# A conditioned residual layer's second matrix product as 2x2 blocks with seven block products in place of eight

### Which function is being tuned?

```python
# layer 0, per sample; its session picks the weights (128 x 256 and 256 x 128)
h = gelu(W_sess[id].T @ (x * channel_mask) + b_sess[id])
x = x + (W2.T @ h + b2) * length_mask
# layer 1: W 2048x2048, 8 experts of rank 16, the best two by logits
base = x @ W.T
logits = x @ Wr.T + 5.0 * onehot(language_id)
gates = softmax over the top two logits, scattered to 8 experts
lora = einsum(x @ A.T (128 columns), gates, B)
out = x + base + 2.0 * lora
```

### What was edited?

Layer 1 is cut into 2x2 blocks: the left matrix has two samples by 1024 columns in a block (A11 to A22), the right one 1024 by 1024 (B11 to B22). From group 1 on seven block products are made, over the left blocks A11, A12, A22 and the sums S1 to S4, and the right blocks B11, B21, B22 and the differences T1 to T4. Group 0 makes the usual eight, while GpSimd computes T1 to T4 (17 builds) and SyncE stores them to DRAM. GpSimd also makes S1 to S4 in each later group. Products that enter several outputs stay in their PSUM banks as running totals, and at nine stage ends a group all four banks are copied (ScalarE) or added (VectorE) into SBUF areas, which are stored from there.

The four samples' left operand is no longer split once: each of the 28 left slices of a group (32 in group 0; two samples by 256 columns) is split where it is used. In groups 0 and 1 every right tile is split in place (136 and 120 tiles); from group 2 on the even tiles are loaded back split, and the odd 60 are loaded raw and split each time. The 136 side columns are matmuls of their own, 192 a group. The turn of x takes two quads at once, in 16 instructions of 32x256 in place of 32 of 32x128. The preamble runs 8 quads; the other 8 of group 0 run inside group 0, with the 16 of group 1. `act_hi` is made on ScalarE alone outside the preamble.

The core of the diff ("..." marks what is left out):

```diff
-PASSES = CHUNKS + 1
-WIDTH = [HALF + SIDE] + [CHUNK] * (CHUNKS - 1) + [HALF]
-FIRST_COLUMN = [DIM - CHUNK] + [c * CHUNK for c in range(CHUNKS - 1)] + [DIM - HALF]
...
+PAIR = GROUP // 2
...
+W_SLOTS = 8
 RAW_SLOTS = 4
+X_SLOTS = 4
+KPAIRS = KH // 2
+AHEAD = 6
+SP_AHEAD = 7
+FIRST_QUADS = 2 * CHUNKS
...
+B11, B12, B22, B21 = 0, 1, 2, 3
+T1, T3, T2, T4 = 0, 1, 2, 3
+SIDE0, SIDE1, SIDE_DIFF = 0, KH, 2 * KH
+FIRST_STAGES = [
+    ("A11", "B", B11, SIDE0, True), ("A12", "B", B21, SIDE1, False),
+    ("A11", "B", B12, None, True), ("A12", "B", B22, None, False), "L12", "L11",
+    ("A21", "B", B11, SIDE0, True), ("A22", "B", B21, SIDE1, False),
+    ("A21", "B", B12, None, True), ("A22", "B", B22, None, False), "L22", "L21",
+]
+STAGES = [
+    ("A12", "B", B21, SIDE1, True), ("A11", "B", B11, SIDE0, True), ("S2", "T", T2, None, False),
+    ("S1", "T", T1, SIDE0, False), ("S4", "B", B22, None, False), "L12", "L11",
+    ("A22", "T", T4, SIDE_DIFF, True), ("S3", "T", T3, None, True), "L22", "L21-L22",
...
+LOW_RANK = {"L12": (0, "bt", 2, False), "L11": (0, "bt", 0, True), "L22": (1, "bt", 2, False),
+            "L21": (1, "bt", 0, True), "L21-L22": (1, "diff", 0, False)}
...
+def tiles_of(stages):
+    out = []
+    for stage in stages:
+        if isinstance(stage, str):
+            half, source, first, starts = LOW_RANK[stage]
+            out += [("gated", half, source, first + j, 0, j, None, starts, True) for j in range(2)]
+            continue
+        left, source, quarter, side, starts = stage
+        for pair in range(KPAIRS):
+            for j in range(2):
+                for k in (2 * pair, 2 * pair + 1):
+                    out.append((left, None, source, quarter, k, j, side, starts and k == 0, k == KH - 1))
+    return out
+FIRST_TILES = tiles_of(FIRST_STAGES)
...
+FIRST_ENDS = [(31, "act", "c11", "copy"), (65, "act", "c12", "copy"), (67, "ve", "c11", "add"),
+              (99, "act", "c21", "copy"), (133, "act", "c22", "copy"), (135, "ve", "c21", "add")]
+ENDS = [(15, "act", "c11", "copy"), (31, "ve", "c11", "add"), (47, "act", "c21", "copy"), (63, "act", "c22", "copy"),
+        (81, "act", "c12", "copy"), (83, "ve", "c11", "add"), (99, "ve", "c21", "add"), (117, "ve", "c22", "add"),
+        (119, "ve", "c21", "add")]
...
+def quad_step(q):
+    return int(4 + 5.4 * (q - FIRST_QUADS)) if q < 27 else 111 + 5 * (q - 27)
+def next_quad_step(q):
+    return int(6 + 7.2 * q)
...
+        def is_split(g, n):
+            return known(g, 0) or known(g, 1) or n % 2 == 1
...
+        area = {"c12": 0, "c22": 1, "c21": 2, "c11": 3}
...
+        right_sums = nc.dram_tensor("right_sums", (2 * KH, P, 4, CHUNK), F32, kind="Internal").ap()
...
+        right_kept = nc.dram_tensor("right_kept", (N // 2, P, 2, CHUNK), F32, kind="Internal").ap()
...
+                for step, (to, whole, part_) in enumerate(((T1, B12, B11), (T3, B22, B12), (T2, B22, T1), (T4, B21, T2))):
+                    if to in (T2, T4):
+                        pool.wait_ge(build_step, done + step - 1 if to == T2 else done + step)
+                    one = nc.gpsimd.tensor_tensor(built[:, i % 2, to], built[:, i % 2, whole], built[:, i % 2, part_],
+                                                  ALU.subtract)
+                    one.then_inc(build_ready if to == T4 else build_step, 1)
...
+            def s3(g, pair):
...
+                nc.gpsimd.tensor_tensor(quarter_of("S3", pair), quarter_of("A11", pair), quarter_of("A21", pair),
+                                        ALU.subtract).then_inc(s3_ready, 1)
...
+            def s1(g, pair):
...
+                nc.gpsimd.tensor_tensor(quarter_of("S1", pair), quarter_of("A21", pair), quarter_of("A22", pair),
+                                        ALU.add).then_inc(s1_ready, 1)
...
+            def s2(g, pair):
+                if pair > 0:
+                    pool.wait_ge(left_ready, slice_no(g, 2 * KPAIRS + pair - 1) + 1)
+                    pool.wait_ge(s4_ready, KPAIRS * (g - 1) + pair)
+                pool.wait_ge(s3_ready, KPAIRS * (g - 1) + pair + 1)
+                nc.gpsimd.tensor_tensor(quarter_of("S2", pair), quarter_of("A22", pair), quarter_of("S3", pair),
+                                        ALU.subtract).then_inc(s2_ready, 1)
...
+            def s4(g, pair):
+                pool.wait_ge(s2_ready, KPAIRS * (g - 1) + pair + 1)
+                nc.gpsimd.tensor_tensor(quarter_of("S4", pair), quarter_of("A12", pair), quarter_of("S2", pair),
+                                        ALU.subtract).then_inc(s4_ready, 1)
...
+            def left_heads(g, m):
...
+                nc.scalar.copy(left[:, m % X_SLOTS, 0], quarter_of(name, pair)).then_inc(left_hi_ready, 1)
...
+            def evict(g, i, j):
+                _, _, name, _ = ends(g)[i]
+                for t in range(PAIR):
+                    wait_bank(sc, g, i, t, j)
+                    if j == 0 and t == 0 and not known(g, 0) and all(e[2] != name for e in ends(g)[:i]):
+                        sc.wait_ge(stored[name], PAIR * DMA * g)
+                    nc.scalar.copy(acc[:, area[name], t, j * CHUNK:(j + 1) * CHUNK], bank(t, j)[:]
...
+                source = row_of(q)[i * BLOCK:(i + 1) * BLOCK, at:at + 2 * CHUNK].rearrange("p (a n) -> p a n", n=P)
+                for j in range(0, P, BLOCK):
+                    to = x1t[j:j + BLOCK, c, at:at + 2 * CHUNK].rearrange("p (a n) -> p a n", n=P)
+                    turned = nc.vector.transpose(to[:, :, i * BLOCK:(i + 1) * BLOCK], source[:, :, j:j + BLOCK])
...
+                before = [e for e in range(i) if ends(g)[e][2] == name][-1]
+                for t in range(PAIR):
+                    wait_bank(ve, g, i, t, j)
+                    wait_evicted(ve, g, before, t, j)
+                    to = acc[:, area[name], t, j * CHUNK:(j + 1) * CHUNK]
+                    nc.vector.tensor_tensor(to, to, bank(t, j)[:], ALU.add).then_inc(ve_evicted, 1)
...
+                for t in range(PAIR):
+                    last = product(side_ps[:, t * SIDE:(t + 1) * SIDE], left[:, m % X_SLOTS, 0, t, k % 2 * P:k % 2 * P + P],
+                                   left[:, m % X_SLOTS, 1, t, k % 2 * P:k % 2 * P + P], side[:, 0, side_tile + k],
+                                   side[:, 1, side_tile + k], begins and t == 0,
+                                   ends_here and t == PAIR - 1)
+                if ends_here:
...
+            def tile(g, n):
...
+                for m, (_, _, start) in enumerate(slices(g)):
+                    if start == n:
+                        pe.wait_ge(left_ready, slice_no(g, m) + 1)
+                if side_tile is not None and j == 1:
+                    side_products(g, n, k)
+                if name == "gated":
+                    pe.wait_ge(gated_lo_ready, 2 * g + half + 1)
+                if is_split(g, n):
+                    pe.wait_ge(w_lo_ready, split_no(g, n) + 1)
+                else:
+                    pe.wait_ge(right_loaded[n % W_SLOTS // 2], DMA * right_loads(g, n))
+                begun = max(i for i in range(n + 1) if tiles(g)[i][5] == j and tiles(g)[i][7])
...
+                for t in range(PAIR):
+                    wait_read(g, n, t, j)
+                    last = product(bank(t, j)[:], *left_of(g, n, t), right[:, n % W_SLOTS, 0], right[:, n % W_SLOTS, 1],
+                                   starts, is_end, resumed)
+                    if t == 0 and is_end:
                         last.then_inc(main_ready, 1)
+                last.then_inc(w_used, 1)
...
+            pe.wait_ge(first_copied, FIRST_QUADS)
+            body(0)
+            body(1)
+            with pe.Fori(2, GROUPS - 1) as g:
+                body(g)
+            body(GROUPS - 1)
```

More of the change, by code:

```diff
@@ L153, in build @@
         act_ready = sem("act_ready")
[L154 to L155 removed]
+        act_hi_ready = [sem(f"act_hi{h}_ready") for h in range(HALVES)]
         act_lo_ready = sem("act_lo_ready")
@@ L235, in row_of @@
[L235 to L261, removed]
+        block = ctx.enter_context(nc.Block())
+        def known(g, value):
+            return isinstance(g, int) and g == value
@@ new lines, in right_loads, with is_diagonal, diag_no @@
+        def right_loads(g, n):
+            return N // W_SLOTS * (g - 2) + n // W_SLOTS + 1
+        def is_diagonal(g, n):
+            left_, half, source, quarter, k, j, *_ = tiles(g)[n]
+            return source == "B" and quarter in (B11, B22) and k // (CHUNK // P) == j and is_split(g, n)
+        def diag_no(g, n):
+            before = sum(is_diagonal(g, i) for i in range(n))
+            if known(g, 0):
+                return before
+            first = sum(is_diagonal(0, i) for i in range(N_FIRST))
+            if known(g, 1):
+                return first + before
+            return (first + sum(is_diagonal(1, i) for i in range(N))
+                    + sum(is_diagonal(2, i) for i in range(N)) * (g - 2) + before)
@@ new lines, in ahead, with bank, ends, last_tile_of @@
+        def ahead(g, n):
```

(202 more changed lines are left out.)

1057 lines of the change are left out of this document (530 added, 527 removed).

### What did one profiled run look like?

The page is one execution under the profiler, slowest core; times in us unless marked ns, Lnnn a source line. Parts: engine busy times, 40 slices in busy tenths (PEclk is TensorE's granted clock), DMA queues, the critical chain, the costliest instruction groups (busy, mean ns, idle before and its releaser), DMA issues.

```text
span 2037.8 us, 28409 instructions
## 1 busy us (share of the span) xinstructions
PE 1988.0 (98%) x9696; PEld 1704.9 (84%) x9696; DVE 1123.9 (55%) x2766; ACT 614.8 (30%) x1058; POOL 440.4 (22%) x346
## 2 busy tenths in 40 slices
PE   6799999999999999999999999999999999999999
PEld 4698888888888888988889888898888988889888
DVE  7878776665646555465554655546565466561000
ACT  5644434322232222332223322232223322231000
POOL 4412213211132111322114212132112321121000
PEclk9999999999999999999999999999999999999999
DMA  3376767655475553755537555375553755547663
GB/s 118 99 253 248 273 231 240 218 171 190 136 219 198 190 171 126 243 194 186 190 108 240 190 198 190 117 235 184 194 194 119 238 174 194 187 145 242 205 208 124
DMA packets 167029, 386.14 MB, mean 189 GB/s; under 512 B 15186, under 2 KB 89042, under 8 KB 163794
## 3 DMA queue, kind: packets, MB, share of 16 engines
q1 hardware_dynamic: 166866, 384.12, 57.0%
HBM read 314.72 MB, written 69.34 MB: 188 GB/s over the span
## 4 chain that ended last, share of the span: by engine, by line
PE 94%; DVE 3%; issue 1%; ACT 0%; DMA 0%; SPq 0%; POOL 0%; ACTq 0%; POOLq 0%; DVEq 0%
PE main_ps L789 26%; PE main_ps L788 26%; PE main_ps L787 26%; PE delta_ps L788 3%; PE delta_ps L787 3%; PE hidden_ps L788 3%; PE delta_ps L789 3%; PE hidden_ps L787 3%; PE hidden_ps L789 3%; DVE act_lo L586 1%; DVE masked L620 1%; DVE act_hi L608 1%; DVE x1t_lo L586 0%; DVE x1t L645 0%; DVE w_split L586 0%
## 5 line engine op out<-in xcount | busy, mean ns | idle before, releaser
L787 PE MATMUL main_ps<-w_split,x1t_hi 128*128 128x512 f32 (+2 forms) x2560 | 921.9, 360 | 18.1 <-issue 10.4
L789 PE MATMUL main_ps<-w_split,x1t_lo 128*128 128x512 f32 (+2 forms) x2560 | 924.2, 361 | 0.0
L788 PE MATMUL main_ps<-w_split,x1t_hi 128*128 128x512 f32 (+2 forms) x2560 | 921.8, 360 | 0.0
L645 DVE STREAM_TRANSPOSE x1t<-rows 32x128 f32<-32x128 f32 x1792 | 541.6, 302 | 30.7 <-POOL rows L427 7.1
L787 PEld LDWEIGHTS main_ps<-w_split,x1t_hi 128*128 128x128 f32 x2560 | 486.4, 190 | 84.6 <-issue 11.2
L788 PEld LDWEIGHTS main_ps<-w_split,x1t_hi 128*128 128x128 f32 x2560 | 486.1, 190 | 65.0
L789 PEld LDWEIGHTS main_ps<-w_split,x1t_lo 128*128 128x128 f32 x2560 | 485.9, 190 | 60.4
L427 POOL TENSOR_TENSOR rows<-rows,masked 128x512 f32<-128x512 f32 x120 | 160.4, 1336 | 714.3 <-DVE masked L620 714.3
L478 ACT ACTIVATE act<-hidden_ps,sess_raw 128x512 f32<-128x512 f32 x256 | 174.9, 689 | 422.9 <-PE hidden_ps L789 406.9
L420 POOL TENSOR_TENSOR x_lo<-rows,x_hi 128x512 fp32r<-128x512 f32 x120 | 159.9, 1332 | 626.4 <-ACT x_hi L470 626.4
L608 DVE CAST act_hi<-act 128x512 fp32r<-128x512 f32 x128 | 62.3, 486 | 417.3 <-ACT act L478 412.8
(11 more groups left out here) (75 smaller groups left out, 1134.3 us busy)
## 6 DMA issues: line engine op xcount, KB each, us to landing
w_split<-split_kept SPq DMA_DIRECT2D x336, 512.0 KB, 3.3
w_split<-split_kept SPq DMA_DIRECT2D x112, 392.0 KB, 4.2
out<-staged SPq DMA_DIRECT2D x128, 256.0 KB, 5.3
w_split<-split_kept SPq DMA_DIRECT2D x112, 256.0 KB, 3.0
split_kept<-w_split SPq DMA_DIRECT2D x48, 512.0 KB, 2.9
rows<-x SPq DMA_DIRECT2D x22, 1024.0 KB, 7.2
w_raw<-w_mid SPq DMA_DIRECT2D x24, 512.0 KB, 4.4
bt_raw<-bt SPq DMA_DIRECT2D x32, 256.0 KB, 4.9
```

Of the source, the lines that this page charges most:

```text
L645: turned = nc.vector.transpose(to[:, :, i:i + BLOCK], source[:, :, j:j + BLOCK])
L787: nc.tensor.matmul(out_, left_hi, right_hi, start=start, stop=False)
L788: nc.tensor.matmul(out_, left_hi, right_lo, start=False, stop=False)
L789: return nc.tensor.matmul(out_, left_lo, right_hi, start=False, stop=stop)
```

### How long did it take before?

| | |
|---|---|
| time, median of 3 executions | 2036.73 us (2035.75 to 2038.28) |
| the profiled execution: time, span of its instructions | 2039.66 us, 2037.8 us |
| TensorE (PE) busy | 1988.0 us, 98%, 9696 matmuls |
| VectorE (DVE) busy | 1123.9 us, 55% |
| ScalarE (ACT) busy | 614.8 us, 30% |
| GpSimd (POOL) busy | 440.4 us, 22% |
| DMA | 386.14 MB, mean 189 GB/s, 57% of 16 engines' span |
| mean granted clock of TensorE | 0.993 |

### What happened to the run time?

Run time went up by 3.6%.

The changed kernel takes 2109.68 us (median of 4 executions, 2105.74 to 2111.87) against 2036.6 us: a ratio of 1.0355, 95% interval 1.0342 to 1.0367, so 73 us slower.

A forecast was written before the change was run, and what follows sets the result against it. TensorE was taken to bound the kernel, with VectorE bounding group 0. The terms -140 - 40 + 55 - 5 + 45 were summed to 85 us less, about 1955 us, with a range of 1905 to 2030 us.

The forecast's parts named there:

- The direction: Whole kernel: faster at 0.83, within 0.2% at 0.03, slower at 0.14; 85 us less, about 1955 us.
- Group 0, taken at its VectorE sum: Group 0: VectorE work of 102 + 143 + 26 + 32, some 303 us, bounds it, about 55 us longer than before.
- a split tile: VectorE's work in group 0: each split tile costs 0.75 us, with 136 tiles there.
- a rest of layer 0: VectorE's work per quad: two rests at about 0.85 us each, in a quad of 6 us in all.
- Waits in groups 0 and 1: Groups 0 and 1: 15 us allowed for new waits, as PSUM evictions stand behind other work in VectorE's queue.
- Group 1: Group 1: 242 us by the same sum of VectorE's work, 5 us less than before.
- The steady groups: Five steady groups: some 224 us of TensorE each, 24 less, with 5 to 6 us of new waits a group.
- the 192 narrow matmuls: Matmuls of 136 columns, per group: between 60 and 114 ns each, so 12 to 22 us.
- the 912 wide ones: Full-width matmuls, per group: 227 ns each, 207 us.
- VectorE fits in beside TensorE there: Steady groups: VectorE's work comes to about 195 of 224 us, so it fits.
- The preamble: Preamble of 93 us: half as many quads, giving back about 40 us.
- The slow side that was named: VectorE delays evictions and contends with GpSimd's sums: steady groups 240 us, first two 340 and 270, about 2050 us; slower 0.14.

### Why was the prediction wrong?

The main cause of the outcome is the set-up of the scheme in groups 0 and 1. 256 right tiles are split in place, GpSimd makes the differences for the right blocks, and rows of x land late. Groups 0 and 1 took 357 and 283 us, against 252 and 249 before. The stretch from the first turn of the gated low-rank values in group 0 to that in group 2 took 633 us for 501, and TensorE idled 92 us of it, at a mean granted clock of 0.92. With three of these costs cut in one kernel (the splits of right tiles made on 64 columns of 512, the differences left out, the rows loaded in halves and earlier) the stretch took 550 us, and the total was 2014.2 us in place of 2109.7, under the 2036.6 us before. Why 49 us of the stretch remain, and what part of them is the landing of raw tiles, stays open.

**The direction.** Forecast were 1955 us (its terms add up to 85 us less, 1952) and faster; measured were 2109.7 us, 73 slower. Two terms of the forecast carry most of the miss, both the same way: groups 0 and 1, 80 us too short (560 us with 15 us for waits, for 640), and the five steady groups, 63 us too short in all.

**Group 0, taken at its VectorE sum.** The forecast added VectorE's work in group 0 to 303 us and took that for its length, 55 us more than a group before. VectorE was busy 320 us there, but the group lasted 357. The step that failed is that an engine's sum of work was taken for the length of a stage in which five engines work in order and wait for each other. Where VectorE was relieved of 114 us in groups 0 and 1, the stretch fell by 47; where GpSimd's differences were left out, by 29; where rows of x were loaded earlier, by 19. With about 290 matmuls fewer in those groups the stretch stayed within 2 us. The sum itself was 17 us low as well: a split tile was taken at 0.75 us from the kernel before and took 0.945 us here, 0.765 with GpSimd's differences left out; a rest of layer 0 was taken at 0.85 us, where the kernel before had 0.934 in its steady groups and group 0 took 0.937.

**Waits in groups 0 and 1.** 15 us were allowed for them, for PSUM banks that are copied out late. In the stretch TensorE waited 51 us for such copies and additions, 26 for ScalarE's and 25 for VectorE's, and 30 us more for operands of layer 0's pieces (the quads).

**Half clock, not in the sum at all.** Behind a wait of 11 us TensorE ran at a granted clock of 0.50, 1.2 GHz, and then at 1.00: 127 matmuls of 512 columns in the stretch started 0.4 to 0.5 us apart where the others take 0.23, about 25 us in all; the kernel before had none. They are part of the 48 us that TensorE was busy longer in the stretch than before, for about as many matmuls (541.5 for 493.3 us, 2386 for 2410); 10 of the others come with the kinds of matmuls that it holds, and 13 were not traced. The Trainium skill, "TensorE: Matmul & The Clock Gate", section "HAM oscillation — how this bites in real kernels", describes a kernel whose waits throttle the engine over and over; the trace agrees, with 0.92 where TensorE idles 92 us and 0.98 where it idles 32.

**Group 1** was forecast 5 us shorter than before, at 242 us, again by VectorE's work. It took 283 us, 34 more than before, with VectorE busy for 235 of them: there the sum was near and the length was not.

**The steady groups.** The forecast was 24 us less TensorE time a group and 5 to 6 us of new waits, so 18 us net and some 229.5 us a group. Measured are 242.1 us, 6.5 us net. TensorE's busy time fell by 12.3 us a group (234.2 for 246.5), not 24. The mis-sized terms, by the distances of starts, are the 192 narrow matmuls (136 columns), for which 17 us was allowed and which took 20 us (0.104 us each), and the 912 wide ones (512 columns), which were put at 207 us and took about 214. They were counted at a bare 227 ns; most start 230 ns apart, and the one behind six narrow ones starts 0.28 us before its successor. With 144 of 192 narrow ones left out a group took 229 us for 242, 90 ns for each. New idle time was 5.3 us a group (7.8 for 2.5), as forecast. That VectorE fits in beside TensorE there was right: with 31 us less of its work in each group they still took 242 us.

On the narrow matmuls the Trainium skill, "TensorE: Matmul & The Clock Gate", section "LDWEIGHTS (loading the stationary operand)", gives the time of a weight load as its columns over 1.2, an estimate of 107 ns for 128 columns. The 0.104 us of the narrow matmuls agree with that, and matmuls of 256 columns took only 114 ns in the kernel before. That the weight load is what spaces them was not tested by itself.

**The preamble.** With half the quads it was forecast to give back 40 us. It gave back 31: group 0 starts at 60 us for 91. But the quads that moved into group 0 made it longer. With all 16 in the preamble again group 0 started 47 us later and was 28 us shorter, so the move was worth 15 us of the whole time (2125.0 for 2109.7), not 40.

**The slow side that was named**, VectorE's late evictions and contention with GpSimd, came nearer. Contention is there: a split tile took 0.945 us in group 0 and 0.765 with the differences left out. Evictions cost what was allowed in the steady groups and three times as much in the first two; placing them a tile earlier made two steady groups 9 us longer. Its price of 2050 us had steady groups of 240 us and first groups of 340 and 270, for 242, 357 and 283 measured; with the preamble and the last group these make up the 60 us that it was too low.

### What carries over to other kernels?

An arithmetic saving of an eighth on the bound engine has to be priced against the whole kernel, set-up included: here it gave 12 us of TensorE time in each steady group, and the two groups that prepare the operands lost 140 us. When an engine other than TensorE comes to nine tenths of a stage, do not take its sum of busy time for the stage's length: add the waits between engines that work in order, and the clock that TensorE loses behind them. A product that is peeled off a wide one into narrow matmuls does not cost by its columns: 136 columns took 0.104 us here, and 512 took 0.23.

### What was not expected of the hardware?

VectorE's instructions on SBUF tensors got longer when GpSimd worked, and small ones most for their size. A rest of 512 columns took 945 ns in group 0 and 765 with GpSimd's differences left out. Over the whole changed kernel the 433 such rests during which GpSimd ran nothing took 688 ns on average, and the 71 that lay wholly under GpSimd's instructions 1406 ns. An instruction on two columns (gap) took 678 ns on average, against 166 for one on four before: 164 with GpSimd idle, 1172 under its instructions. A rest cut from 512 to 64 columns still took 403 ns in groups 0 and 1 (309 when GpSimd was relieved too), so the cut freed less than its columns. Those that read PSUM beside one SBUF tensor (the additions to acc) stayed at 680 to 684 ns throughout, and transposes at 436. Both rows below are from the kernel with the cut rests, 153 to 732 us.

```profile
L828 DVE TENSOR_TENSOR right<-raw,right 128x64 fp32r<-128x64 f32 x230 | 90.2, 403 | 63.3 <-ACT right L726 62.2
...
L924 DVE TENSOR_TENSOR acc<-acc,main_ps 128x512 f32<-128x512 f32 x32 | 20.4, 681 | 0.1
```

The Trainium skill, "SBUF — State Buffer", section "SBUF: two separate sides", says that VectorE and GpSimd share one port pair under an exclusive lock, which a VectorE instruction with two SBUF inputs needs against a GpSimd one that reads SBUF. The runs agree for the subtractions that grow and for the additions from PSUM and the transposes that do not. One more kind grew, with a single SBUF tensor: the mask of the session's weights (sess_hi), 349 ns with GpSimd idle and 1382 under its instructions.
